# Low parts of the first expert's weights made by TensorE in PSUM instead of by VectorE

## The diff under test

For expert 0, TensorE forms `I * raw + (-I) * w_hi` in PSUM for eight chunks of up to 512 columns, and ScalarE copies each chunk to `w_lo`. This happens in front of the product on `missed_sum`, where the first 11 dummy products stood; the 10 in front of the sums become a wait for the last copy. Before it, ScalarE makes `-I`. VectorE keeps only the last piece, `split_low_rest`. `work1` now shares the room of `work`.

```diff
+LOW_CHUNKS = [(c, min(c + 512, REST_AT)) for c in range(0, REST_AT, 512)]
+LOW_BANKS = [3, 0, 1, 2, 4, 5, 3, 0]
...
-        work1 = sb("work1", [P, N], F32)
+        work1 = work[:, 0, :]
...
+        minus_ident = sb("minus_ident", [P, P], F32R)
...
-            pe.wait_ge(searched, 1)
-            keep_clock_up(11, XNT[0])
+            def low_parts():
+
+                pe.wait_ge(raw_loaded[0], 16 * LOADS)
+                pe.wait_ge(minus_ready, 1)
+                pe.wait_ge(sim_copied, B)
+                pe.wait_ge(signs_counted, TPB * len(passes))
+                for n, (c0, c1) in enumerate(LOW_CHUNKS):
+                    if n >= 6:
+                        pe.wait_ge(low_read, n - 5)
+                    out = ps[:, LOW_BANKS[n], 0:c1 - c0]
+                    nc.tensor.matmul(out, ident[:], raw[0][:, c0:c1], start=True, stop=False)
+                    pe.wait_ge(w_hi_ready, 1 + max(i for i in range(NP) if PIECES[i][0] < c1))
+                    nc.tensor.matmul(out, minus_ident[:], w_hi[0][:, c0:c1], start=False, stop=True).then_inc(low_done, 1)
+
+            low_parts()
             pe.wait_ge(missed_ready, 1)
...
-            keep_clock_up(10, XNT[0])
+            pe.wait_ge(low_read, len(LOW_CHUNKS))
             symmetrise(0)
...
+            act.wait_ge(const_ready, 1)
+            nc.scalar.activation(minus_ident[:], ident[:], ACT.Copy, scale=-1.0).then_inc(minus_ready, 1)
             act.wait_ge(small_loaded, 32)
...
+            def low_part(n):
+                act.wait_ge(low_done, n + 1)
+                c0, c1 = LOW_CHUNKS[n]
+                nc.scalar.copy(w_lo[0][:, c0:c1], ps[:, LOW_BANKS[n], 0:c1 - c0]).then_inc(low_read, 1)
+
+            low_part(0)
+            low_part(1)
             act.wait_ge(ln1_ready, 2)
             for j in range(NT):
+                if j in (2, 4, 5, 6, 7):
+                    low_part({2: 2, 4: 3, 5: 4, 6: 5, 7: 6}[j])
                 nc.scalar.activation(xs[:, j, :], xs[:, j, :], ACT.Identity, scale=ln_scale[:, j:j + 1],
                                      bias=ln_bias[:, j:j + 1]).then_inc(base_ready, 1)
+
+            low_part(7)
+            act.wait_ge(low_read, len(LOW_CHUNKS))
+            act.sem_inc(w_lo_ready, NP - 1)
...
-            nc.vector.sem_inc(searched, 1)
...
-            for i in range(len(GU_PIECES)):
-                w_low(0, i)
+            dve.wait_ge(w_hi_ready, NP)
+            split_low_rest(nc.vector, 0).then_inc(w_lo_ready, 1)
             x_lo(0)
-            for i in range(len(GU_PIECES), NP):
-                w_low(0, i)
```

More of the change, by code:

```diff
@@ L259, in xattn_moe_kernel @@
         extra_down_done, extra_y_ready = sem("extra_down_done"), sem("extra_y_ready")
+        minus_ready, low_done, low_read = sem("minus_ready"), sem("low_done"), sem("low_read")
         const_step, const_ready = sem("const_step"), sem("const_ready")
@@ L265, in xattn_moe_kernel @@
         sim_done, sim_copied, sig_ready = sem("sim_done"), sem("sim_copied"), sem("sig_ready")
-        sim_stats, searched = sem("sim_stats"), sem("searched")
+        sim_stats = sem("sim_stats")
         guess_ready = [sem(f"guess_ready{b}") for b in range(B)]
```

## What the kernel has to compute

```python
x = x + xattn(ctx, layernorm(x))      # x (4, 256, 256), ctx (4, 256, 64)
    # sim = Q K^T / 16 from ctx; keep the 76 largest of each row of 256
    # A = sigmoid(sim) * mask; A = (A + A^T) / 2
    # result = (1 - g) * layernorm(x) + g * A
x = x + moe(layernorm(x))             # 1024 tokens, 8 experts, 2 for each token
    # logits = xn @ router_w.T; top 2; softmax of the two
    # y = (silu(xn @ gate.T) * (xn @ up.T)) @ down.T, F = 688, H = 256
    # out = sum over the two experts of prob * y
```

## Where the time went without the edit

| | us |
|---|---|
| time, median of 3 (199.6 to 199.94) | 199.7 |
| time of the profiled execution | 199.0 |
| its span | 197.3 |
| TensorE busy (matmul) | 160.3 |
| VectorE busy | 143.5 |
| ScalarE busy | 106.7 |
| GpSimd busy | 95.1 |

### Its profile

The page is one execution under the profiler, slowest core; times in us unless marked ns, Lnnn a source line. Parts: engine busy times, 40 slices in busy tenths (PEclk is TensorE's granted clock), DMA queues, the critical chain, the costliest instruction groups (busy, mean ns, idle before and its releaser), DMA issues.

```text
span 197.3 us, 3369 instructions
## 1 busy us (share of the span) xinstructions
PE 160.3 (81%) x1155; PEld 154.6 (78%) x1155; DVE 143.5 (73%) x392; ACT 106.7 (54%) x227; POOL 95.1 (48%) x136
## 2 busy tenths in 40 slices
PE   5940001999847999999999999999999999999930
PEld 5830001999837889999999999999999999999920
DVE  5557399988987498859859859849949949955410
ACT  2055898404550158487487487477477477544100
POOL 8278825005343770005835835835844844526260
PEclk9995555699965899999999999999999999999995
DMA  3899200003342249387388388379488321305040
GB/s 85 271 370 358 81 3 0 0 5 106 110 143 83 84 119 316 109 245 218 39 263 262 39 248 270 39 246 278 50 254 265 42 62 11 44 0 57 0 56 0
DMA packets 18499, 25.82 MB, mean 131 GB/s; under 512 B 6832, under 2 KB 12464, under 8 KB 18480
## 3 DMA queue, kind: packets, MB, share of 16 engines
q1 hardware_dynamic: 14464, 20.38, 30.4%
q0 software_dynamic: 3856, 5.06, 15.4%
q10 hardware_dynamic: 160, 0.15, 0.3%
HBM read 21.35 MB, written 4.49 MB: 131 GB/s over the span
## 4 chain that ended last, share of the span: by engine, by line
PE 68%; DVE 13%; POOL 7%; issue 5%; DMA 3%; ACT 1%; ACTq 0%; POOLq 0%; DVEq 0%
PE ps L550 17%; PE ps L509 12%; PE ps L515 12%; PE ps L510 11%; PE ps L376 4%; PE ps L499 3%; PE ps L560 2%; POOL out L1262 2%; DMA ctx_sb<-in_ctxT 1%; PE ps L380 1%; PE ps L421 1%; DVE stats L801 1%; DMA xg<-xn_rows,gather_ids 1%; PE ps L424 1%; POOL deviation L1189 1%
## 5 line engine op out<-in xcount | busy, mean ns | idle before, releaser
L1262 POOL DMA_INDIRECT out<-y,scatter_ids x24 | 39.5, 1645 | 55.2 <-DVE y L1062 50.1
L509 PE MATMUL ps<-xt_hi,w_hi 128*128 128x288 f32 (+1 forms) x176 | 50.3, 301 | 0.1
L510 PE MATMUL ps<-xt_hi,w_lo 128*128 128x288 f32 (+1 forms) x176 | 49.3, 295 | 0.0
L293 DVE TENSOR_TENSOR w_lo<-raw,w_hi 128x688 fp32r<-128x688 f32 (+2 forms) x48 | 39.9, 850 | 0.2
L515 PE MATMUL ps<-xt_lo,w_hi 128*128 128x288 f32 (+1 forms) x176 | 38.1, 298 | 0.0
L376 PE MATMUL ps<-ones_f 128*128 128x128 f32 x84 | 16.3, 368 | 22.8 <-DVEq L971 21.7
L1252 POOL DMA_INDIRECT xg<-xn_rows,gather_ids x24 | 27.7, 1156 | 12.8 <-issue 7.0
L509 PEld LDWEIGHTS ps<-xt_hi,w_hi 128*128 128x128 f32 (+1 forms) x176 | 32.6, 185 | 0.5 <-DVE att L1032 0.4
L376 PEld LDWEIGHTS ps<-ones_f 128*128 128x128 f32 x84 | 15.0, 274 | 22.9 <-DVEq L971 21.8
L510 PEld LDWEIGHTS ps<-xt_hi,w_lo 128*128 128x128 f32 (+1 forms) x176 | 32.8, 187 | 0.0
L716 ACT CAST w_hi<-raw 128x688 fp32r<-128x688 f32 (+1 forms) x42 | 32.5, 791 | 0.2
(11 more groups left out here) (158 smaller groups left out, 263.1 us busy)
## 6 DMA issues: line engine op xcount, KB each, us to landing
raw<-in_down SPq DMA_DIRECT2D x8, 640.0 KB
raw<-in_gate SPq DMA_DIRECT2D x8, 624.0 KB
raw<-in_up SPq DMA_DIRECT2D x8, 624.0 KB
xn_rows<-xn SPq DMA_DIRECT2D x2, 528.0 KB, 3.0
xs<-in_x SPq DMA_DIRECT2D x1, 1024.0 KB, 7.0
raw<-in_down_rest SPq DMA_DIRECT2D x16, 48.0 KB
raw<-in_gate SPq DMA_DIRECT2D x8, 64.0 KB
raw<-in_up SPq DMA_DIRECT2D x8, 64.0 KB
```

The lines of the kernel that those rows point to most:

```text
L293: return ns.tensor_tensor(w_lo[slot][:, c0:c1], raw[slot][:, c0:c1], w_hi[slot][:, c0:c1].bitcast(F32), ALU.subtract)
L509: nc.tensor.matmul(out, w_hi[s][:, c:c + width], xt_hi[:, k, :], start=(k == 0), stop=False)
L510: nc.tensor.matmul(out, w_lo[s][:, c:c + width], xt_hi[:, k, :], start=False, stop=False)
L1262: pool.indirect_dma_start(out=out_rows, in_=y[e % 2][t][:], in_offset=None, out_offset=bass.IndirectOffsetOnAxis(ap=scatter_ids[0:rows, c: ...
```

## Timing with the edit

Run time went up by 0.54%.

| | before | after |
|---|---|---|
| time, median of 11 | 199.92 us (199.35 to 200.45) | 200.59 us (199.96 to 202.62) |
| ratio | | 1.0054 (1.003 to 1.0078) |
| profiled execution | 199.0 us, span 197.3 us | 201.64 us, span 199.9 us |

The change makes the kernel slower by 0.54%. The profiled execution of after is one of its slower ones, and that of before (199.0 us) is faster than all eleven in the table. The 2.6 us between the two profiles therefore overstate the change; they are used for where the time goes, not for how much the median moves.

What follows compares the result with a forecast made beforehand. VectorE's searches bound the kernel up to the masks, then TensorE's sums, turns and logits. Costs of 0.8 and 1.7 us less 0.5 gave +2.0 us, taken as +1.4 us: 201.1 us, range 199.2 to 203.0.

Steps and rivals of the forecast that it cites:

- The clock falls at the sums, after the gap, and costs 1.7 us: TensorE, idle about 2 us before the sums, drops its clock and does 3.4 us of chain at half speed: +1.7 us.
- The case that the prediction reasoned from: After 54.68 us in the kernel before, 0.9 us of idle was enough for the clock to go from 1.00 to 0.52.
- Nothing behind takes it back: After the sums, no later part of the kernel recovers the 1.7 us lost to the lower clock.
- The stall in expert 0 goes, worth about 0.4 us: Two low parts (1.55 us) on VectorE delay the first hidden product; TensorE's 0.38 us wait goes, gaining about 0.4 us.
- Perhaps a further 0.2 us from shorter gather issues: If GpSimd's gather issues shrink too, the gain is perhaps 0.6 us instead of about 0.4 us.
- The clock rises near 35 us, the chunks end near 39.7 us and the masks come 0.8 us late: Before the masks: four chunks done by the rise near 35 us, the rest by 39.7 us; masks some 0.8 us later.
- ScalarE's copies end near 41.1 us, level with the sums: ScalarE's copies of the chunks end near 41.1 us, just level with the start of TensorE's sums.
- The full case: Late masks and clock fall both cost in full: +0.8 +1.7 -0.5 = +2.0 us.
- one of the two costs: Either the masks coming 0.8 us later or the clock falling at the sums, 1.7 us; if smaller, less than +2.0 us.
- The strongest way to the other side: Early chunks raise the clock by 32 us, it holds, only the 0.4 to 0.6 us gain remains: 199.2 us; faster 0.20.

## Looking back

### Why the prediction of a slower kernel was right, and which terms were off

The main cause is the clock. The change removed the ten dummy products that ran on TensorE right ahead of the sums and put only a wait in their place. TensorE was then idle for 2.41 us. The granted clock went from 1.00 (2.4 GHz) to 0.50 (1.2 GHz) near 42.7 us, 1.4 us after the sums had begun, and came back near 46.2 us, in the middle of sums and logits that are the critical chain. They took 9.82 us in place of 8.19 us. A second cost, of 0.76 us, is that the first expert's gathered rows were ready later; its reason stays open (below). With the ten dummies put back behind the low parts (writing to another free PSUM bank) and nothing else altered, the kernel took 198.95 us against 201.27 us for the changed kernel and 199.40 us for the kernel before, all on one chip. Leaving the dummies out of the kernel before, with no other edit, made it 2.8 us slower (202.21 us). The same sum, two matmul records, took 0.85 us in windows with a granted clock of 0.50 and 0.43 us in windows of 1.00. The Trainium skill, page "TensorE: Matmul & The Clock Gate", Part 1, gives TensorE's clock gate two states, 1.2 GHz when idle and 2.4 GHz when busy, set by how busy the engine has been recently. The trace agrees: its steady windows read 0.50 or 1.00.

Point by point:

- **The clock falls at the sums, after the gap, and costs 1.7 us.** Right. The step from the first sum to the first pick grew by 1.63 us in one profile of the changed kernel and by 1.55 us in the other. The case that the prediction reasoned from was weaker than it took it to be: in the kernel before, the clock fell at about 55.5 us after an idle stretch of 0.9 us, but TensorE had also been busy for only 0.34 us between 51.5 and 52.5 us, so that fall does not show that 0.9 us alone is enough.
- **Nothing behind takes it back.** Right: from the first pick to the first gather's issue it was 13.01 us before and after, and the last expert's down products were as late (2.23 us) as expert 0's.
- **The stall in expert 0 goes, worth about 0.4 us.** Right: from `xt_hi` to the first down product 10.70 us in place of 11.11 us. The kernel before with only VectorE's last two low parts of expert 0 moved ahead of `xt_lo` had nearly the same, 10.71 us, and took 198.98 us against 199.40 us.
- **Perhaps a further 0.2 us from shorter gather issues.** Wrong for the changed kernel; borne out by one profile in which the clock held. The third issue did shorten, from 1.21 us to 0.89 us, but in the changed kernel the landing that TensorE waits for came later and not earlier. With the dummies put back the issue was 0.89 us too, and `xt_hi` started 5.46 us after the first issue in place of 5.78 us.
- **The clock rises near 35 us, the chunks end near 39.7 us and the masks come 0.8 us late.** Right in one execution, wrong in the other. In one profile the clock rose at 32.5 us, the chunks ended at 38.83 us and the masks started 0.17 us later than before. In the other it rose near 35 us, the chunks ended near 39.7 us and VectorE waited 1.13 us for the product on `missed_sum`; the masks started 0.71 us and the first sum 0.80 us later than in the kernel before.
- **ScalarE's copies end near 41.1 us, level with the sums.** Forecast 0.7 us too late, and harmless: 40.39 us and 40.31 us in the two profiles; TensorE waited for VectorE's masks.
- **Not in the sum: the gathers.** In all three profiles in which the clock fell at the sums, `xt_hi` started 6.54, 6.99 and 6.66 us after the first gather was issued; in the three in which it did not, 5.78, 5.46 and 5.75 us. One of the late ones is the kernel before without its dummies, so the move of the low parts is not needed for it. The third gather lands later: in the first pair, TensorE's wait for it grew from 0.31 us to 1.08 us. It went with the missing dummies in all three, but why a gather lands later when the chain ahead of it comes about two microseconds or more later was not tried and stays open. The Trainium skill, page "DMA: Bandwidth & Descriptors", section "Latency and other measured facts", puts HBM access at 0.2 us on average and 2 us at high load; no run here separates that from other reasons.
- **The sum.** The full case was forecast at +2.0 us (0.8 for the masks, 1.7 for the clock, less 0.5) and taken down to +1.4 us (201.1 us) to allow for one of the two costs being smaller; no sum stands behind that step. Measured were +0.67 us in the medians of 11 and +1.87 us in the comparison on the chip of the experiments. The first profile has +2.23 us at expert 0, close to the full case, but partly by luck: the masks and sums were only 0.25 us late, and the 0.76 us of the gathers, which the forecast did not have, took the place of the rest. The second profile has both costs, +0.80 and +1.21 us, and its first down product came 3.16 us later than before. How many chunks run at full clock depended on the execution. What made the better executions of the first comparison only 199.96 to 200.3 us can't be read off, since the two profiles of the changed kernel are of slow executions, 201.64 us and 202.39 us. The mean granted clock of each execution does not settle it: four with 0.929 or 0.930 took 199.96 to 200.75 us, and seven with 0.914 to 0.919 took 200.11 to 202.62 us.
- **The strongest way to the other side** was that the early chunks lift the clock by 32 us, the work ends before 38.3 us and the clock holds through the gap. In one of the two profiles the first part nearly came true (the rise at 32.5 us, the end of the chunks at 38.83 us); the clock did not hold in either.

### What to carry to other kernels

The dummy products that counted here are the last ones ahead of a critical stretch: real work that replaces them has to run up to the start of that stretch, or the dummies between stay. Here TensorE lacked work from 38.9 to 41.3 us, and ten products that nobody reads were worth 2.3 us. By the profiles about 1.7 us of that is the clock (sums and logits in 8.09 us in place of 9.82 us); most of the rest is the gathers, for which the reason is open. And before work is moved to another engine, look whether reordering it on its own engine gives the gain: two low parts made 3.4 us earlier on VectorE (from 66.0 us in place of 69.4 us) gave 0.42 us, as much within the noise as eight chunks through PSUM with the dummies kept (0.45 us).

### What was not expected of the hardware

- The low level lasted from about 40.8 us to 47.6 us in the kernel before without its ten dummies, and from about 42.7 us to 46.2 us in the changed kernel, though the sums began within 0.3 us of each other (41.56 and 41.34 us). A gap of nearly the same length (2.47 and 2.41 us) cost 2.94 us in the one and 1.63 us in the other.
- Work of the same program is not granted the same clock in each execution: in two profiles of the changed kernel the rise came at 32.5 us and near 35 us, and its times spread over 2.7 us and 1.8 us in the two comparisons, against 1.1 us for the kernel before in both.
- In the three profiles in which the chain ahead of the first expert's gathers was late, `xt_hi` started 0.8 to 1.2 us later after their issue than in the kernel before, though no edit touched the gathers.
